# Two causal attentions on one core: the second gets stacks of 98 rows in tiles of its own, and both prologues get unread matmuls

**Trace summary.** How to read it: one execution, slowest core, us unless ns; L and a number is a source line. 1 busy time by engine, 2 the same in 40 slices (tenths; PEclk the granted TensorE clock), 3 DMA queues, 4 the chain that set the end, 5 groups by cost and what they waited for, 6 DMA issues and landing times. The chain is left out here.

```text
span 2725.5 us, 44399 instructions
## 1 busy us (share of the span) xinstructions
PE 2106.4 (77%) x13288; PEld 1265.2 (46%) x13289; DVE 1583.9 (58%) x4585; ACT 1048.0 (38%) x2498; POOL 335.1 (12%) x425
## 2 busy tenths in 40 slices
PE   5888399999998655539999999997601999999900
PEld 3444155555554444314444444434501778787800
DVE  3888387888873333357666666633633444444469
ACT  0111046666666111106555555552122333333300
POOL 0000101111111000011111111110075000000072
PEclk8999679999999877758666666667755999999955
DMA  3666845555550466553343232303276111111172
GB/s 115 177 186 182 183 107 129 130 125 120 118 118 13 125 158 162 153 94 95 85 104 87 74 69 52 58 10 102 85 249 208 39 38 38 38 38 38 33 233 79
DMA packets 337239, 289.41 MB, mean 106 GB/s; under 512 B 192160, under 2 KB 286368, under 8 KB 335568
## 3 DMA queue, kind: packets, MB, share of 16 engines
q1 hardware_dynamic: 327120, 256.63, 36.9%
q0 software_dynamic: 8064, 26.42, 2.8%
q10 hardware_dynamic: 1920, 4.72, 0.9%
HBM read 166.88 MB, written 119.54 MB: 105 GB/s over the span
## 5 line engine op out<-in xcount | busy, mean ns | idle before, releaser
L1716 ACT ACTIVATE a_p<-a_st 128x512 f32<-128x512 f32 (+3 forms) x1536 | 675.4, 493 | 520.0 <-PE a_st L1757 506.6
L1757 PE MATMUL a_st<-a_q,a_k 98*128 98x512 f32 (+7 forms) x1536 | 584.0, 447 | 22.1 <-ACT a_p L1716 8.8
L1733 PE MATMUL a_r<-a_k,a_q 48*128 48x512 f32 (+7 forms) x1536 | 482.8, 448 | 132.8 <-DMA a_k<-k_high 92.3
L1645 DVE CUSTOM_DVE_ANT_0 a_kept<-a_r,mask 128x128 f32<-128x128 f32 (+3 forms) x1024 | 455.9, 486 | 186.3 <-PE a_r L1733 181.5
L1757 PEld LDWEIGHTS a_st<-a_q,a_k 98*128 98x128 f32 (+1 forms) x1536 | 310.6, 223 | 318.1 <-ACT a_p L1716 186.6
L1774 PE MATMUL a_o<-a_p,a_v 128*32 128x512 f32 (+3 forms) x3072 | 396.7, 596 | 0.0
L1648 DVE TENSOR_REDUCE a_mx<-a_r 128x1 f32<-128x512 f32 x512 | 329.4, 685 | 104.3 <-PE a_r L1733 102.2
L1733 PEld LDWEIGHTS a_r<-a_k,a_q 96*128 96x128 f32 (+1 forms) x1536 | 282.0, 229 | 222.2 <-DMA a_k<-k_high 93.1
L1627 POOL TENSOR_SCALAR_AFFINE_SELECT a_p<-a_p 128x512 f32<-128x512 f32 x256 | 163.0, 637 | 1067.0 <-ACT a_p L1716 1067.0
L1159 PE MATMUL ex_h<-ex_xh,w_high 128*128 128x128 f16 x1152 | 247.4, 226 | 0.1
L1159 PE MATMUL ex_h<-ex_xl,w_high 128*128 128x128 bf16 x1152 | 240.4, 220 | 0.0
(11 more groups left out here) (182 smaller groups left out, 2419.6 us busy)
## 6 DMA issues: line engine op xcount, KB each, us to landing
a_v<-v_rows SPq DMA_DIRECT2D x128, 128.0 KB, 4.6
sw<-w_dram SPq DMA_DIRECT2D x16, 1024.0 KB, 5.5
a_q<-q_high SPq DMA_DIRECT2D x120, 128.0 KB, 3.8
a_k<-k_high SPq DMA_DIRECT2D x120, 128.0 KB, 4.2
sorted_rows<-a_zeros POOLq DMA_DIRECT2D x8, 1152.0 KB, 5.5
ex_xc<-sorted_rows SPq DMA_DIRECT2D x72, 128.0 KB, 2.0
expert_rows<-ex_yc SPq DMA_DIRECT2D x72, 128.0 KB, 1.7
q_high<-lp_out SPq DMA_DIRECT2D x32, 256.0 KB
```

The costliest lines, as they stand in the source:

```text
L1645: nc.vector.tensor_tensor_reduce(kept[:, n % BANKS, 0:width], scores, mask[:, 512 - width:512], 1.0, 3 * MASKED, ALU.add, ALU.max, best).t ...
L1716: nc.scalar.activation(prob[:, h, u % KEPT, 0:width], ps_st[s % 3][:, 0:width], ACT.Exp, scale=scale).then_inc(p_ready, 1)
L1733: return nc.tensor.matmul(ps[e][:, 0:width], part_of(0, g, h, 0, depth)[:, qt * P:(qt + 1) * P], part_of(1, g, h, 0, depth)[:, k0 * P:k0 * ...
L1757: nc.tensor.matmul(ps_st[s % 3][:, 0:width], part_of(1, g, h, 0, depth + 2)[:, j * P:(j + 1) * P], part_of(0, g, h, 0, depth + 2)[:, q0:q0 ...
```

**Old kernel.**

- time, median of 3 runs: 2734.96 us (2726.13 to 2742.04)
- the profiled execution's own time: 2727.19 us
- span of its profile: 2725.5 us
- TensorE busy, matmuls: 2106.4 us (77%)
- VectorE busy: 1583.9 us (58%)
- ScalarE busy: 1048.0 us (38%)
- GpSimd busy: 335.1 us (12%)
- mean granted TensorE clock: 0.802

**Task.**

```python
# first: q_for_k, k_lat are [4, 16, 1024, 32]
att = jnp.einsum('bhql,bhkl->bhqk', q_for_k, k_lat) * L ** (-0.5)
att = jnp.where(causal[None, None], att, -jnp.inf)
att = jax.nn.softmax(att, axis=-1)
y_lat = jnp.einsum('bhqk,bhkl->bhql', att, v_lat)
...
# second: q, k, v are [4, 16, 1024, 16]
scores = jnp.einsum('bhqd,bhkd->bhqk', q, k) / jnp.sqrt(jnp.float32(hd))
scores = jnp.where(causal, scores, jnp.finfo(scores.dtype).min)
attn = jax.nn.softmax(scores, axis=-1)
o = jnp.einsum('bhqk,bhkd->bhqd', attn, v)
```

**Modification.** In the second attention every head gets a tile of its own, and each of its 16-row parts is loaded twice, in neighbouring rows, so that its stacks have 96 and 98 rows like those of the first. The scores become twice as large, and the scale in the exponential is halved. The branch for two heads in a tile goes away. In the prologue of both attentions, each pair of row scores is followed by two matmuls of a constant bf16 tile of ones, as wide as the row scores, into two PSUM banks that the column scores overwrite later; nobody reads them.

```diff
-def attention(nc, t, name, cst, mask, qk, vs, part_rows, scale, os, xs=None):
+def attention(nc, t, name, cst, mask, flat, qk, vs, rows, scale, os, xs=None):
...
-    together = P // (4 * part_rows)
-    tiles = GROUP // together
-    depth = 3 * part_rows
+    copies = L // rows
+    depth = 3 * L
...
-    stack = [[t.sbuf(f"{name}_{w}{n}", [P, T], F32R) for n in range(SETS * tiles)] for w in "qk"]
+    stack = [[t.sbuf(f"{name}_{w}{n}", [P, T], F32R) for n in range(SETS * GROUP)] for w in "qk"]
...
-    def place_of(g, h):
-        return g % SETS * tiles + h // together, P // together * (h % together)
-
     def part_of(w, g, h, first, rows):
-        n, base = place_of(g, h)
-        return stack[w][n][base + first:base + first + rows]
+        return stack[w][g % SETS * GROUP + h][first:first + rows]
...
-                    eng.dma_start(part_of(w, g, h, part * part_rows, part_rows).bitcast(F32),
-                                  qk[w][hl][GROUP * g + h, 0:part_rows, :]).then_inc(loaded[g % SETS][pair], 16)
+                    src = qk[w][hl][GROUP * g + h, 0:rows, :]
+                    if copies > 1:
+                        src = src.unsqueeze(1).to_broadcast([rows, copies, T])
+                    eng.dma_start(part_of(w, g, h, part * L, L).bitcast(F32), src).then_inc(loaded[g % SETS][pair], 16)
...
-                    nc.scalar.activation(prob[:, h, u % KEPT, 0:width], ps_st[s % 3][:, 0:width], ACT.Exp, scale=scale).then_inc(p_ready, 1)
+                    nc.scalar.activation(prob[:, h, u % KEPT, 0:width], ps_st[s % 3][:, 0:width], ACT.Exp, scale=scale / copies).then_inc(p_ready, 1)
...
-                if together == 1:
-                    for e in range(2):
-                        if n + e >= BANKS:
-                            pe.wait_ge(r_free, n + e + 1 - BANKS)
-                        scores(e).then_inc(r_ready, 1)
-                else:
-                    if n >= BANKS:
-                        pe.wait_ge(r_free, n + 2 - BANKS)
-                    for e in range(2):
-                        scores(e).then_inc(r_ready, 1)
+                for e in range(2):
+                    if n + e >= BANKS:
+                        pe.wait_ge(r_free, n + e + 1 - BANKS)
+                    scores(e).then_inc(r_ready, 1)
...
+            def keep_busy(k):
+
+                for n in range(2):
+                    nc.tensor.matmul(ps_st[n][:, 0:ROWS[k % UNITS][2]], flat[:, 0:P], flat[:, 0:ROWS[k % UNITS][2]], start=True, stop=True)
+
             for k in range(PIECES):
                 row_scores(0, k)
+                keep_busy(k)
             for k in range(EARLY):
                 row_scores(1, k)
+                keep_busy(k)
...
+        flat = t.sbuf("flat", [P, 512], BF16)
...
+                nc.gpsimd.memset(flat[:, :], 1.0)
...
-            attention(nc, Tools(nc, ctx, sems), "a1", cst, mask, qk, vs, 2 * HD, float(L) ** -0.5, os)
+            attention(nc, Tools(nc, ctx, sems), "a1", cst, mask, flat, qk, vs, 2 * HD, float(L) ** -0.5, os)
...
-            attention(nc, Tools(nc, ctx, sems), "a2", cst, mask, qk, vs, HD, float(HD) ** -0.5, os, xs)
+            attention(nc, Tools(nc, ctx, sems), "a2", cst, mask, flat, qk, vs, HD, float(HD) ** -0.5, os, xs)
```

**Forecast.** The prediction took TensorE to bind the second loop, at a clock falling between two levels. Its sum was 2735 - 123 + 3 = 2615 us, with zero net for the unread matmuls, shaded to 2612 us, range 2590 to 2642.

**Outcome.** Run time went down by 4.5%.

The kernel takes 2614.24 us with the change (median of 4; 2609.6 to 2621.83), beside 2738.5 us (2726.13 to 2749.4) for the kernel before on the same chip: the ratio is 0.955, with a 95% interval of 0.9499 to 0.9601. The profiled execution took 2618.74 us, with a span of 2617.0 us; its mean granted clock is 0.879 (0.802 before).

What follows compares the result with a forecast made beforehand.

Steps and rivals of the forecast that it cites:

- The main cause: Second attention's loop: with the first's depth, tiles and waits it runs as the first's does, 637 - 514 = 123 us less.
- the last 3 us: Whole kernel: the summed forecast of 2615 us was shaded to 2612 us.
- The 637 us for the old second loop: Second attention's loop before the change: its 768 column scores take about 637 us at a mean granted clock of 0.67.
- The shallow stacks cost no less than the deep ones: Score matmuls in the loops: 50-row scores of 512 columns take 601 ns against 429 ns for the deeper ones.
- The loop should stand twice the bytes: Second attention's loop: doubled q and k bytes are bearable, as in the first; only the first load gets some 3 us later.
- Zero net for the ones: Both prologues: the extra matmuls lose about 12 us each at a low clock or return about 5 us per loop start.
- The 12 us: Each prologue, clock staying low: 20 us of extra matmuls beside 28 us of scores, against some 36 us of VectorE.
- The case for a slower kernel: Second loop: doubled loads starve 16 groups, about 10 us each, and prologues lose 12 us each: near 2790 us; chance 0.03.

**Why the prediction was right, and where it was not.**

**The main cause, forecast rightly.** The prediction said that the loop over the 16 groups of the second attention (the second loop), with the depth of the first's stacks, would run as the first's does, 123 us shorter, because it would be granted the full clock. The kernel went from 2738.5 to 2614.2 us, and in the profiles the second loop went from 635.7 us at a mean granted clock of 0.67 to 511.7 us at 0.99: 124 us less.

**The cause is the number of rows, shown by taking the other differences away.** With the new stacks and without the ones (the unread matmuls in the prologues) the loop took 512.2 us. With the ones and the old stacks it took 640.2 us. With a tile for every head and the new waits, but 48 and 50 rows, it took 667.0 us, at a clock that went on swinging between 0.50 and 1.00 although PE was busy for 663.05 us of it. With 96 and 98 rows of which half held zeros it took 516.6 us at 0.98; these last two kernels were run once each. That the clock is what makes the time is seen on the value products, whose shape no kernel changed: they took 870 ns each at the swinging clock and 605 ns at the full one.

**The total is closer than its terms.** The forecast 2612 us is 2 us off, and that is luck in part. The sum gave the ones nothing where the profiles show some 9 us, and the last 3 us were shaded off without a reason. The 637 us for the old second loop stand in none of its rows: the window there is 640.00 us long, and the loop, cut at its ends, takes 635.7 us. The two profiled executions differ by 108.5 us and the medians by 124.3 us, and executions of the kernel before lie 23 us apart, so 2 us can't be told from chance.

**"The shallow stacks cost no less than the deep ones": nearly right, on evidence that did not show it.** The prediction compared durations taken at two different clocks. At the full clock, 46 of a group's 48 steps add up to 27.8 us for two heads of 48 rows in one tile and to 28.6 us for the deep stacks: the old stacks were 3% cheaper. The same 48 rows in tiles of their own took 28.6 us as well. Sharing a tile paid at the half clock, where a group took 46.1 us with two heads in a tile (mean clock 0.52) and 52.9 us with tiles of their own (0.54). In the Trainium skill, the page "TensorEngine Tiling (Array Packing)", section "Key Properties", says that different tiles can load weights and multiply in parallel. The trace agrees: in the kernel before, at the half clock, a column score and a row score both begin at 1350.78 us, while with own tiles four such matmuls in a row begin some 0.43 us apart. The change gave this up and still won, since it brought the full clock.

**"The loop should stand twice the bytes": right.** In the second loop PE waited for no load of q or k, at 129 GB/s instead of 69. The first load came 2.8 us later (20.5 us instead of 17.7), where 3 us were forecast; with the same loads and no ones it took 18.0 us, so even that much is not certain.

**"Zero net for the ones": the step that failed.** The prediction gave the unread matmuls two outcomes: either the clock stays low in a prologue, for a loss of 12 us, or it rises early, and the start of the loop gives 5 us back. In the first attention it rose early (0.98 from 340 to 355 us) and gave nothing back. The prologue did not get shorter, 35.1 us instead of 33.4, because VectorE's maxima bind its middle, at 14.98 busy us of 15. Then the clock fell to 0.50 at the start of the loop and stayed there for 23 us, where without the ones the loop starts at 0.50 and rises after 10 us. The first loop took 520 us in all three profiles with ones ahead of it, and 511 to 514 us in the five without. The other outcome, a clock that stays low, came only with the old stacks: there the second prologue went from 35.6 to 43.6 us, a loss of 8 us. The 12 us had set PE's work against 36 us of VectorE, but that is the prologue's length; VectorE is busy for 30.4 and 31.2 us of the two before the change. In the second attention the ones were worth nothing that could be seen: the prologue took 34.5 us with them and 33.4 us without, the loop 511.7 and 512.2 us. By the profiles they cost some 9 us in the first attention. The whole times don't resolve this: without the ones in the first attention the median was 2609.2 us, beside 2609.5 us for the full change.

**The case for a slower kernel** was that the doubled loads, beside the zero fill, would starve every group of the second loop, at 10 us each. No group waited for them. (Its terms, 160 and 24 us on top of 2612, make 2796 us, not 2790.)

Left open: why the clock fell back behind the first prologue for 23 us and behind the second one only briefly (0.65 over the first 4 us of that loop, 0.97 over the next 11, then 1.00). In both, PE waited 2.9 us for the first group's maxima just before. Open as well is how many rows, between 48 and 96, the loop needs to keep the clock: no run shows a depth in between.

**What to carry to other kernels.**

A TensorE that is busy nearly all the time can still run at half speed: compare the duration of an instruction whose shape two stages share, and the granted clock of the stages, before counting work. Here deeper matmuls that do twice the arithmetic made the loop 124 us shorter. Rows of zeros kept the clock as well as copies did, but writing them once made the stage ahead some 25 us longer. Work that was added only to lift the clock gave nothing in a prologue that VectorE binds; look first at what binds there.

**What the runs showed of the hardware that was not expected.**

- Rows of zeros held the clock as rows of numbers do: 0.98 in the second loop with half of the 96 and 98 rows zero (one execution), 0.99 with copies.
- A fully busy PE can stay at the lower level: with unread matmuls of 128 rows between scores of 48 rows it was busy 43.27 of 43.55 us, at 0.50 throughout. With the same matmuls between scores of 96 rows the mean over the prologue was 0.93, though PE was busy for only 29.25 of 34.50 us.
- The clock can fall at the start of dense work: from 371 us of the changed kernel, 1.5 us into the first loop, PE was busy for 22.96 of 23.00 us, and the clock, 1.00 just before, was 0.51 over this stretch.
- Two heads in one tile saved 13% of a group near the half clock (46.1 us against 52.9 us with tiles of their own), but 3% of the same steps at the full clock (27.8 us against 28.6 us).
